# An attention and feed-forward kernel: VectorE's side work in four streams with a planned order

**Profile.** The page is one execution under the profiler, slowest core; times in us unless marked ns, Lnnn a source line. Parts: engine busy times, 40 slices in busy tenths (PEclk is TensorE's granted clock), DMA queues, the critical chain, the costliest instruction groups (busy, mean ns, idle before and its releaser), DMA issues.

```text
span 1007.6 us, 29055 instructions; the slowest of 8 cores (1001.6 to 1007.6 us)
## 1 busy us (share of the span) xinstructions
PE 907.1 (90%) x11484; PEld 481.3 (48%) x11484; DVE 632.8 (63%) x914; ACT 918.5 (91%) x1003; POOL 69.6 (7%) x150
## 2 busy tenths in 40 slices
PE   3799899999998999998987999998988999889884
PEld 3345555555444555544543554554444444444441
DVE  4635666652456787677765877758665356854565
ACT  2679999999998999999987999999989999999961
POOL 3201111210000000000001000000001000010000
PEclk9989999999999999999988999999999999999995
DMA  8502234540100000100103010000003110041011
GB/s 194 142 13 85 86 106 122 124 115 2 31 14 7 17 18 17 18 7 2 49 7 132 18 17 13 17 7 7 28 27 132 18 25 15 28 153 28 7 43 42
DMA packets 46290, 48.70 MB, mean 48 GB/s; under 512 B 35152, under 2 KB 35280, under 8 KB 46160
## 3 DMA queue, kind: packets, MB, share of 16 engines
q1 hardware_dynamic: 38352, 27.71, 10.1%
q0 software_dynamic: 7520, 18.62, 7.1%
q10 hardware_dynamic: 288, 0.52, 0.1%
HBM read 35.70 MB, written 8.39 MB: 44 GB/s over the span
## 4 chain that ended last, share of the span: by engine, by line
ACT 70%; issue 11%; PE 9%; DVE 7%; DMA 2%; POOL 0%; DVEq 0%; SPq 0%; ACTq 0%; POOLq 0%
ACT ptu L985 69%; PE ob L572 2%; PE spa L822 1%; PE spb L822 1%; DMA xbuf<-x_own 1%; DVE oacc L702 1%; DVE r1t L707 1%; DVE oacc L697 1%; DMA wvb<-wv 1%; DVE oacc L699 1%; PE sda L535 1%; PE sdb L535 1%; PE sdb L502 1%; DVE lnst L594 1%; DVE oacc L649 0%
## 5 line engine op out<-in xcount | busy, mean ns | idle before, releaser
L985 ACT ACTIVATE ptu<-spa 128x1024 bf16<-128x1024 f32 x492 | 556.1, 1130 | 23.9 <-PE spa L822 23.7
L985 ACT ACTIVATE ptu<-spb 128x1024 bf16<-128x1024 f32 x492 | 556.7, 1131 | 19.3 <-PE spb L822 18.7
L572 PE MATMUL ob<-vab,ptu 128*128 128x65 bf16 x7872 | 393.9, 195 | 1.8 <-DVE vab L659 1.2
L572 PEld LDWEIGHTS ob<-vab,ptu 128*128 128x128 bf16 x7872 | 288.1, 98 | 203.8 <-issue 203.8
L822 PE MATMUL spa<-qt,k2t 64*128 64x512 bf16 x984 | 195.7, 384 | 28.7 <-ACT ptu L985 20.1
L822 PE MATMUL spb<-qt,k2t 64*128 64x512 bf16 x984 | 195.4, 385 | 21.1 <-ACT ptu L985 19.0
L822 PEld LDWEIGHTS spa<-qt,k2t 64*128 64x128 bf16 x984 | 58.4, 93 | 118.2 <-issue 104.9
L822 PEld LDWEIGHTS spb<-qt,k2t 64*128 64x128 bf16 x984 | 58.1, 93 | 111.5 <-issue 97.6
L890 DVE TENSOR_TENSOR oacc<-oacc,ob 128x520 f32<-128x520 f32 x52 | 36.2, 697 | 79.8 <-PE ob L572 79.8
L707 DVE SCALAR_TENSOR_TENSOR r1t<-oacc 128x1024 bf16<-128x1024 f32 x40 | 49.0, 1226 | 6.3 <-DVE oacc L702 5.9
L702 DVE SCALAR_TENSOR_TENSOR oacc<-oacc 128x1024 f32<-128x1024 f32 x40 | 49.0, 1225 | 3.9
(11 more groups left out here) (134 smaller groups left out, 633.6 us busy)
## 6 DMA issues: line engine op xcount, KB each, us to landing
xbuf<-x_own SPq DMA_DIRECT2D x16, 512.0 KB, 6.8
xbuf<-x_oth SPq DMA_DIRECT2D x16, 512.0 KB, 4.2
out<-xbuf POOLq DMA_DIRECT2D x14, 512.0 KB, 3.1
xbuf<-x_own POOLq DMA_DIRECT2D x12, 512.0 KB, 7.9
wqb<-wq POOLq DMA_DIRECT2D x8, 256.0 KB, 8.1
xtra<-x_own SPq DMA_DIRECT2D x4, 512.0 KB, 6.7
xtra<-wp POOLq DMA_DIRECT2D x8, 256.0 KB, 4.7
ot<-on SPq DMA_TRANSPOSE x38, 2.3
```

The lines of the kernel that those rows point to most:

```text
L572: r = te.matmul(osum[:, hd, c * 65:(c + 1) * 65], ptu[:, g % NPT, hd * 512 + c * 128:hd * 512 + (c + 1) * 128], vab[:, CHUNKS[s][i], :], s ...
L985: sc.activation(ptu[:, g % NPT, :], sps[g % 2][:], AF.Exp, scale=0.125 / SCORE_SCALE).then_inc(ex, 1)
```

**Old kernel.**

| what | value |
|---|---|
| time, median of 3 runs | 1008.28 us (1007.58 to 1059.9) |
| the profiled execution's own time | 1009.14 us |
| its span, slowest of 8 cores | 1007.6 us (1001.6 to 1007.6) |
| granted TensorE clock, mean of each core | 0.973 to 0.981 |
| TensorE matmul busy | 907.1 us (90%) |
| ScalarE busy | 918.5 us (91%) |
| VectorE busy | 632.8 us (63%) |
| GpSimd busy | 69.6 us (7%) |
| chain that ended last | ScalarE 70%, issue 11%, TensorE 9%, VectorE 7%, DMA 2% |

**Reference program.**

```python
# x: (4, 4096, 1024) float32; 16 heads of 64, one key and one value projection for all heads
r = layernorm(x)
q = einsum('bnd,hkd->bnhk', r, query_proj)
k = einsum('bmd,dk->bmk', r, key_proj)
v = einsum('bmd,dv->bmv', r, value_proj)
attn = softmax(einsum('bnhk,bmk->bnhm', q, k) / 8)
x = x + einsum('bnhv,dhv->bnd', einsum('bnhm,bmv->bnhv', attn, v), output_proj)
s = einsum('btd,dm->btm', layernorm(x), Win) + bin_          # m: 64
g = einsum('btmh,mh->btm', relu(s[..., None] * W1 + b1), W2) + b2   # h: 16
x = x + einsum('btm,md->btd', g, Wout) + bout
```

**Patch.** VectorE's one stream becomes four, each in its own order: evacuations of the side banks (`evac_side`), layer norms of the output tiles (`norm_side`), feed-forward steps (`ffn_side`) and the polynomial (`poly_side`). The plan interleaves them slot by slot. The list `USES` is fixed only for the first phase; behind it `choose` appends, as a side bank comes free in the plan, either the next tile of VectorE's exponentials or the next other work. The slot at which such a tile's product with the values runs is chosen by the plan too, where its exponential is done in the plan, at the latest near the end of the pair. There are 43 tiles of this kind in place of 40, so that ScalarE has 981 exponentials in place of 984, and they are spread otherwise over the pairs (from 0 to 3 a pair). `peb` has six buffers in place of four, and the polynomial's first temporary `ez` has two. The scores of such a tile no longer wait, in the plan, for a buffer of `peb`. The costs that the plan counts for some steps change a little (72 to 75, 125 to 117, 130 or 132).

```diff
-OFF = {1: [(8, 16), (24, 28)], 2: [(8, 16), (24, 28)], 3: [(8, 20)]}
-OFFS = [[] if k == 0 else OFF[k] for k, _, _, _ in SEGS]
-OFFS[len(SEGS) - 24] = [(8, 25), (24, 28)]
-CHUNKS = [[c for c in range(a, b) if c not in dict(OFFS[s])] for s, (_, _, a, b) in enumerate(SEGS)]
+OFF = {1: [1, 2, 3, 2, 3, 2, 2, 2], 2: [2, 2, 3, 2, 2, 2, 2, 2], 3: [2, 0, 0, 2, 1, 2, 1, 1]}
+OFFS = [[] if k == 0 else [(2 * o + 1) * 16 // OFF[k][i] for o in range(OFF[k][i])] for k, i, _, _ in SEGS]
+CHUNKS = [[c for c in range(a, b) if c not in OFFS[s]] for s, (_, _, a, b) in enumerate(SEGS)]
...
-NE = 4
+NE = 6
...
-        seg = len(SEGS) - 24 + p
-        here = [("E", OFF_NO[seg, j], h) for j in range(p > 0, len(OFFS[seg])) for h in range(2)]
-        ahead = [("E", OFF_NO[seg + 1, 0], h) for h in range(2)] if p < 23 and OFFS[seg + 1] else []
-        late = rest[0][0] not in ("s2", "fo")
-        o += here + rest[:late] + ahead + rest[late:]
-    return o + [("ot", LAST, NHP - 1)]
-USES = phase_a_order() + later_order()
+        at = SEG_AT[len(SEGS) - 24 + p]
+        o += [(at + 26 * n // len(uses), u) for n, u in enumerate(uses)]
+    return o + [(NG, ("ot", LAST, NHP - 1))]
+USES = phase_a_order()
...
+def needs(u):
+    kind, a, b = u
+    if kind == "Q":
+        return [("onr", 8 * (a - 2) + b + 1 if a >= 2 else 0)]
+    if kind == "E":
+        return [("sev", max(USE_NO.get(q, 1 << 20) for q in queries_of(OFF_TILES[a][0])) + 1)]
+    if kind == "ot":
+        return [("onr", 8 * a + b + 1)]
+    if kind in ("op", "oq"):
+        return [("otd", heads_of(a) + 1)]
+    if kind == "s2":
+        return [("trd", NTILES + GROUPS[a][-1] + 1)]
+    if kind == "fo":
+        return [("g2c", GROUP_OF[a] + 1)]
+    return []
...
+PATIENCE = (30, 8)
+URGENT = 20
...
+    def choose():
+        j = done["E"]
+        if USES[-1][0] == "E" and USES[-1][2] == 0:
+            u = ("E", j, 1)
+            done["E"] += 1
+        else:
+            waiting = j - sum(at.get(("exv", i + 1), 1 << 30) <= now[0] + 1 for i in range(j))
+            tile = (j < len(OFF_TILES) and waiting < 2 and j - done["epv"] < NE and ok([("onr", 8)], 0)
+                    and ok(needs(("E", j, 0)), 1))
+            due = others and now[0] >= others[0][0] and ok(needs(others[0][1]), 1)
+            if tile and (not due or now[0] < others[0][0] + PATIENCE[now[0] > SEG_AT[-9]] and (waiting == 0 or USES[-1][0] != "E")):
+                u = ("E", j, 0)
+            elif due:
+                u = others.pop(0)[1]
+            else:
+                return None
+        USE_NO[u] = len(USES)
+        USES.append(u)
+        return u
...
+        off = [j for j in range(done["epv"], len(OFF_TILES)) if OFF_TILES[j][0] == s]
+        if off and not (6 <= r and ok([("exv", off[0] + 1)], 1) or r >= n - 1 - len(off)):
+            off = []
+        off_at[g] = off[:1]
+        forced += force(want + [("exv", j + 1) for j in off[:1]], "v")
+        for j in off[:1]:
+            note("epv", j + 1)
+            done["epv"] += 1
...
-        while head["pe"] is not None and ok(head["pe"], 1):
+        while ready("pe", 0.5):
             if pe_lag + t + switch + PIECE - slot > PE_LAG:
                 break
-            run("pe", pe, "pe")
+            run("pe", "p")
...
+        due = [j for j in range(done["epv"], len(OFF_TILES)) if ("exv", j + 1) not in at
+               and SEG_AT[OFF_TILES[j][0] + 1] - g < URGENT]
+        for w in dve_sides:
+            while not (w == "ff" and due and g % 2) and ready(w, 1) and dve_lag + head[w][1] <= room:
+                dve_lag += head[w][1]
+                run(w, "p")
...
-        peb = r1t[:, 0].rearrange("p c t -> p (c t)").rearrange("p (n x) -> p n x", n=NE)
+        peb = r1t[:, 0:2].rearrange("p s c t -> p (s c t)").rearrange("p (n x) -> p n x", x=1024)
         etmp = oacc[:, :, :, :].rearrange("p a b c -> p (a b c)")
-        ez, em, eu, ew = (etmp[:, 1024 * i:1024 * (i + 1)] for i in range(4))
-        ez_i, em_i = ez.bitcast(mybir.dt.int32), em.bitcast(mybir.dt.int32)
+        em, eu, ew = (etmp[:, 1024 * i:1024 * (i + 1)] for i in range(3))
+        ez = [etmp[:, 3072:4096], peb[:, NE:NE + 2].rearrange("p n x -> p (n x)").bitcast(F32)]
+        ez_i = [z.bitcast(mybir.dt.int32) for z in ez]
+        em_i = em.bitcast(mybir.dt.int32)
...
-                    yield [free, ("sev", need + 1), ("epv", a - NE + 1)]
+                    yield [free] + needs(USES[n])
...
-        def dve_side(v, note):
+        def evac_side(v, note):
...
+                need = [("smd", n + 1)]
+                if kind == "E":
+                    need += [("onr", 8), ("exv", a - 1)]
+                elif kind == "s2":
+                    need += [("g2c", a)]
...
+                    elif b == 0 and a >= 2:
+                        v.wait_ge(exv, a - 1)
+                    v.tensor_scalar(ez_i[a % 2][:, b * 512:(b + 1) * 512], bank[:],
+                                    (127 - POLY_SHIFT) * 2.0 ** 23, 0.0, op0=ALU.add,
+                                    op1=ALU.max).then_inc(sev, 1)
...
-                if late:
-                    li = late.pop()
-                    yield [("agg", li + 1)], 82
-                    ln_norm(v, li)
-                    note("trd", li + 1, TR_LAG)
...
+        def norm_side(v, note):
+            for a in range(GROUPS[-1][0]):
+                li = NTILES + a
+                yield [(("op", a, 1), 1)], 70
+                v.wait_ge(sev, USE_NO["op", a, 1] + 1)
+                ln_stats_a(v, li)
+                yield [], 90
+                ln_stats_b(v, li)
+                note("agg", li + 1)
+                yield [("agg", li + 1)], 82
+                ln_norm(v, li)
+                note("trd", li + 1, TR_LAG)
...
+        def ffn_side(v, note):
+            for a in range(len(GROUPS) - 1):
+                w, f = 128 * len(GROUPS[a]), 16 * a
+                for p in range(8):
+                    yield [(("s2", a, 0), 1)], 60
+                    if p == 0:
...
+        def poly_side(v, note):
+            for j in range(len(OFF_TILES)):
+                z, z_i = ez[j % 2], ez_i[j % 2]
+                yield [(("E", j, 1), 1)], 75
+                v.wait_ge(sev, USE_NO["E", j, 1] + 1)
+                v.wait_ge(exv, j) if j else None
+                v.tensor_scalar(em_i, z_i, 0x7FFFFF, 0x3F800000, op0=ALU.bitwise_and,
+                                op1=ALU.bitwise_or).then_inc(pol, 1)
+                yield [], 75
+                v.tensor_scalar(z_i, z_i, -0x800000, None, op0=ALU.bitwise_and).then_inc(pol, 1)
+                yield [], 117
+                v.wait_ge(pol, 5 * j + 1)
+                v.scalar_tensor_tensor(eu, em, POLY[0], em, op0=ALU.add, op1=ALU.mult).then_inc(pol, 1)
+                yield [], 117
+                v.scalar_tensor_tensor(ew, em, POLY[2], em, op0=ALU.add, op1=ALU.mult).then_inc(pol, 1)
+                yield [], 130
+                v.wait_ge(pol, 5 * j + 4)
+                v.scalar_tensor_tensor(ew, ew, POLY[3], z, op0=ALU.add, op1=ALU.mult).then_inc(pol, 1)
+                yield [("epv", j - NE + 1)], 132
+                v.wait_ge(pol, 5 * j + 5)
+                if j >= NE:
+                    v.wait_ge(epv, j - NE + 1)
+                v.scalar_tensor_tensor(peb[:, j % NE, :], eu, POLY[1], ew, op0=ALU.add,
+                                       op1=ALU.mult).then_inc(exv, 1)
+                note("exv", j + 1)
...
+        counts, moves, off_at = pace(pe_side, {"ev": evac_side, "ln": norm_side, "ff": ffn_side,
+                                               "po": poly_side})
...
+            def side_work(g, part):
+                run(evac, counts["ev", part].get(g, 0))
+                run(norm, counts["ln", part].get(g, 0))
+                run(ffns, counts["ff", part].get(g, 0))
+                run(poly, counts["po", part].get(g, 0))
+            for gen in (evac, norm, ffns, poly):
+                next(gen)
...
-                run(gen, counts["dve_s"].get(g, 0))
+                side_work(g, "s")
...
```

More of the change, by code:

```diff
@@ L123, in later_order @@
         if k < LAST:
-            rest = [("Q", k + 1, c) for c in QUERIES_IN[i]] + parts[i]
+            uses = parts[i] + [("Q", k + 1, c) for c in QUERIES_IN[i]]
         elif i < 4:
-            rest = parts[2 * i] + parts[2 * i + 1]
+            uses = parts[2 * i] + parts[2 * i + 1]
         else:
-            rest = [[("op", 12, 0), ("op", 12, 1), ("op", 13, 0), ("op", 13, 1)],
+            uses = [[("op", 12, 0), ("op", 12, 1), ("op", 13, 0), ("op", 13, 1)],
                     [("s2", 3, 0)],
@@ L185, in pace @@
     pe_lag = dve_lag = 0
+    others = later_order()
+    off_at = {}
+    done = {"epv": 0, "E": 0}
     def note(name, value, later=0):
@@ L193, in ok @@
         return all(v <= 0 or at.get((name, v), 1 << 30) <= now[0] - lag for name, v in need)
[L195 to L203, removed]
-        n = 0
[L205 to L213, removed]
+    def choose():
[17 more added lines that the diff above has]
```

(115 more changed lines are left out.)

84 lines of the change are left out of this document (25 added, 59 removed).

**After the run.** Change in run time: -3.2%.

The kernel after takes 975.79 us (975.70 to 975.81 in 4 runs), the kernel before 1008.6 us; the ratio is 0.9678, with a 95% interval of 0.9659 to 0.9697. That is 3.2% faster, 32.8 us by the medians. The forecast was 990.5 us, with a range of 982 to 1003.

A forecast was written before the change was run, and what follows sets the result against it. The prediction took ScalarE's exponentials to bound the last three blocks, and summed 1008.3 - 2.8 (three tiles) - 17.0 (TensorE's waits) + 2.0 (new shorter waits) = 990.5 us, range 982 to 1003.

The forecast's parts named there:

- 17.0 us for the waits: Between 300 and 975 us, TensorE's six waits for VectorE polynomials hold back ScalarE; nearly all 17.0 us expected to go.
- the case in which all 23.1 go: All 23.1 us of ScalarE's waits for scores between 300 and 975 us vanish, giving 982.4 us.
- The 2.0 us for new waits: Some 2 us return as shorter waits, as three more tiles and their matmuls go to engines with little slack.
- The prediction's way to the other side: VectorE falls behind in the first block with three-tile pairs, stalls doubled: 1028.6 us; slower by over 2% had chance 0.05.
- The tail after the last exponential stays.: The time behind ScalarE's last exponential was expected to stay, with no term in the sum.
- The first phase stays.: The kernel's first phase, like its start, was expected to stay, with no term in the sum.
- The three tiles as three exponentials: In the last three blocks three more tiles leave ScalarE, each worth one exponential start of 0.92 us, 2.8 us together.
- Separate streams and a late, chosen slot remove this wait.: VectorE's work is badly ordered, not short of capacity; both measures together remove TensorE's waits at fixed product slots, 17.0 us.

**Why the prediction was wrong.**

**The main cause was named rightly.** The prediction said that TensorE, which works in order, waits for VectorE's polynomials and so holds back ScalarE, and that these waits go. They are the main cause of the measured outcome: ScalarE was idle 23.1 us for want of scores behind 300 us before the change and not at all after it, which is worth 25.2 us from start to start of its exponentials, of the 33.4 us by which the span fell. Giving just the six waited-for tiles of the kernel before back to ScalarE, which adds six exponentials, brought the time from 1009.9 to 986.25 us (3.9 us of it behind the last exponential); holding TensorE six times in the kernel after, 23.4 us in all, brought it from 975.8 back to 1009.2 us.

**The terms of the sum that were mis-sized.** The prediction took off 17.0 us for the waits, as TensorE's row gives them, and added 2.0 us for new ones. The measured term is 23.1 us of ScalarE's idle time, 25.2 us counted from start to start, with nothing coming back. Three things were missed:

- A stall costs ScalarE more than TensorE stands. While TensorE stands its granted clock falls to 1.2 GHz and stays there for some microseconds: around the wait of 4.92 us the mean clock of 538 to 545 us was 0.66, and the two matmuls of a score tile took 0.60 us in place of 0.39. With the other work between them the scores came 1.5 us apart (542.37, 543.89 and 545.40 us), while ScalarE takes one in 0.92. ScalarE lost 5.21 us and then 0.77, 0.33 and 0.21. The same was seen with the made holds, 30.8 us lost for 23.4 us of standing. One and the same wait of the kernel before, 2.17 us on core 7 and 2.16 on core 3, shows it best: on core 7 the clock stayed at 1.00, on core 3 it fell (mean 0.81 from 903 to 912 us). ScalarE's exponentials behind it, on core 7 and then on core 3:

```profile
907.51 1.02 ACT L985 ACTIVATE ptu<-spa 128x1024 bf16<-128x1024 f32 x1 [1.95 <-PE spa L822]
```

```profile
907.47 1.02 ACT L985 ACTIVATE ptu<-spa 128x1024 bf16<-128x1024 f32 x1 [2.35 <-PE spa L822]
908.99 1.02 ACT L985 ACTIVATE ptu<-spb 128x1024 bf16<-128x1024 f32 x1 [0.50 <-PE spb L822]
```

  Without the fall it cost 1.95 us, less than TensorE stood, and with it 2.85 us. The prediction had ScalarE's 23.1 us in front of it, and the fall of the clock to 0.86, and took the smaller number; 982.4 us, for the case in which all 23.1 go, stood as the far end and should have been the likeliest case.
- Idle time itself is too small a price. The exponential behind a stall starts late and also has no other to overlap with: the stall above with 5.21 us of idle time put 6.41 us between two starts that are else 0.92 apart, 5.49 us more. Over all the stalls behind 300 us this is 2.1 us.
- The 2.0 us for new waits had no row under it. TensorE at 97% and VectorE at 79% of busy time in a good stretch still had room for three tiles, once their work was in a good order: from 500 to 550 us TensorE went to 49.41 of 50 us and VectorE to 42.42, and ScalarE was never idle. The prediction's way to the other side, VectorE falling behind where a pair has three tiles, didn't happen: no wait for a polynomial is left behind 300 us before the last exponential.

The Trainium skill, in "TensorE: Matmul & The Clock Gate" under Part 1, tells that the throttled clock is the default state and that activity releases it; the traces agree in this, since the lower clock is seen where TensorE has stood, 0.60 us for a pair of score matmuls right behind the wait of 4.92 us. Under Terms the same page of the Trainium skill gives the penalty of a throttled time as that time x (1 - K/N), which is half of it at 1.2 GHz. In the stretch from 500 to 550 us the mean clock of 0.86 means 14 us at the lower level, and so 7.0 us by that rule as an estimate. From start to start ScalarE lost 12.5 us at the two stalls of that stretch, for 8.0 us of TensorE's standing, 4.5 us more. Part of the difference is shown: the clock had fallen before the two waits ended, and 2.7 of the 14 us lie within them, where there is nothing to slow down. The rest stays open.

**"The tail after the last exponential stays."** It didn't: from the start of the last exponential to the end it went from 34.5 to 30.8 us. The plan of the kernel before left TensorE 22 matmuls of the output projection to do behind the last exponential; after the change there were 2. The kernel before without the six waited-for tiles, two of which stand near the end, has 30.6 us there. The stalls are not its cause: with chosen slots alone four of the six waits were gone and the tail was 35.0 us, and with TensorE held six times in the kernel after it stayed at 30.7 us. The 3.7 us come from the order in which the plan does the last block's side work, a term that the prediction put at nothing.

**"The first phase stays."** By the mechanism it did. The slowest core was less idle there by 2.0 us between exponentials, but core 0 was more idle after the change, 16.2 us against 14.8. What differs is a fall of the clock at 56 us, which cores 3 and 7 of the kernel before had in the profiled execution and core 0 had not. That core 7 had none after the change is luck: six of the other seven had one at 38 to 43 us.

**The three tiles as three exponentials, 2.8 us.** Right for the number of tiles, but the new spread did more: with 40 tiles spread as before, two of them in the first pair behind the first block, the kernel after took 986.1 us. It has one wait of 4.3 us, at the second tile of that pair, at which ScalarE is idle 5.9 us. The change has one tile there.

**"Separate streams and a late, chosen slot remove this wait."** The prediction credited the two together. The runs part them in some measure. Chosen slots alone, in the one stream of before, took four of the six waits and brought 1009.9 to 995.6 us. The streams with the planned order, with the tiles spread as before, took five of the six, with fixed slots (986.2 us) as with chosen ones (986.1 us). So the slots add nothing to the streams there. An earlier place in the list alone, without the streams, isn't enough: with three tiles moved up in the fixed list the kernel took 1083.9 us and 12 tiles waited that had not waited before; that the unbroken steps of a polynomial hold up every evacuation behind them is the likely reason, and wasn't shown by itself. The streams without the planned order were not tried, nor were the six buffers for finished exponentials alone: with four the plan is the same to the last slot, in the kernel before and in the one after, and this wasn't run. The second buffer for the scores of the next tile (`ez`) and the changed costs of the plan weren't tried alone either, and what they are worth stays open.

Together: 1008.6 - 2.8 - 25.2 - 3.7 = 976.9 us, and with 1.9 us ahead of 300 us, which are not the change's, 975.0, where 975.8 was measured.

**What to carry to other kernels.**

Price a stall on the engine that bounds the kernel, from start to start of its instructions, not by the wait of the engine that fell behind: the difference is what follows the wait (a lower clock, scores that come too slowly, an overlap that is lost). Look at what stands behind the last instruction of the bounding engine as well, since it is paid in full and only the order of the program moves it. Look for waits one by one, since a few long ones at fixed places (here six, four of them at a pair's second tile) are an error of order that can go as a whole, even on engines that are 97% busy elsewhere. When an in-order engine has work for several consumers, let each kind be a stream that the plan can interleave at single instructions; moving three items forward in one common list made the kernel 7.6% slower.

**What the runs showed of the hardware.**

- With all 8 cores busy the clock was at its upper level all the time that TensorE was kept fed: the mean was 1.00 from 100 to 950 us of the kernel after on core 7, with TensorE busy 809 of these 850 us.
- The clock fell where TensorE stood 2.40 us (pair 0 of before, 0.79 in 309.5 to 313 us) and stayed up on the same core where it stood 2.17 us (pair 21). Whether it falls differs between cores that stand equally long: at the first of these waits it stayed at 1.00 on core 5 (2.39 us), and at the second it fell on core 3 (2.16 us).
- An exponential of 128x1024 lasts 1.02 us alone and up to 1.20 us when the next one overlaps it, yet exponentials start every 0.90 to 0.92 us; durations of ScalarE's rows can't be added up, and starts have to be taken.
- GpSimd's fill of 128x1024 float32 took about 1.0 to 1.2 us (four in 4.16 to 4.89 us).
